# Marks by ScalarE, all second-pass edge tiles between groups, paired groups, filling matmuls and table-by-table loads in a four-layer graph network

### Which function is being tuned?

```python
h = relu(layernorm(x));  W = zeros((1024, 1024)).at[src, dst].add(edge_weight)   # indices past the end are dropped
x = x + h @ W.T + bias0
h = relu(layernorm(x))                       # two SAGE layers, deg_inv = 1 / max(in-degree, 1)
g = relu(h @ W_self0 + mean_in(h) @ W_neigh0 + b0)
x = x + g @ W_self1 + mean_in(g) @ W_neigh1 + b1
h = relu(layernorm(x))                       # GCN with self loops, symmetric norm
x = x + relu(segment_sum((h @ W)[src] * norm, dst) + b)
h = relu(layernorm(x))                       # relational layer, 8 edge types, then a gate
u = h @ root + bias + sum_r(mean_in_of_type_r(h) @ weight[r])
z = concat([u, h]) @ w_gate + b_gate
x = x + tanh(u) * z + h * (1 - z)
```

### What was edited?

Each sum over the marks of a quad is preceded by four filling matmuls, into a bank that nothing reads. The second pass's edge tiles are spread over all places from the third root group to two places before the gate blocks, some places taking two. In that pass ScalarE makes the marks, as relu(1 - |column - destination|), in two passes over 128x128, in place of one comparison on VectorE. From the fourth block on, the first two groups of a block are interleaved part by part (PAIR_ORDER). The loads of the scattered tables wait for each table by itself. The split of the k = 6 table tile is ordered three node tiles earlier on VectorE, the last loads of gate weights come one step earlier, and the gate's own splits of its first block move from the end of the edge tiles to the front of the gate loop. The first cast waits for the keys.

```diff
--- before.py
+++ after.py
@@ -93,21 +93,36 @@
 
 
 
-FIRST_PASS, SECOND_PASS = PARTS * (REL + TILES * RELATIONS + 3), PARTS * (ROOT + 2)
-EDGE_AT = {}
+PLACES = PARTS * GATE_U + 1
+EDGE_AT = [[] for _ in range(PLACES + 2)]
 for _t in range(EDGE_TILES):
-    EDGE_AT[FIRST_PASS + _t * (PARTS * ROOT - FIRST_PASS) // EDGE_TILES] = _t
-    EDGE_AT[SECOND_PASS + _t] = EDGE_TILES + _t
-PLACES = max(EDGE_AT) + 2
-assert len(EDGE_AT) == 2 * EDGE_TILES and PLACES > PARTS * GATE_U
+    for _pass, _from, _to in ((0, PARTS * (REL + TILES * RELATIONS + 3), PARTS * ROOT), (1, PARTS * (ROOT + 2), PARTS * GATE_U - 2)):
+        EDGE_AT[_from + _t * (_to - _from) // EDGE_TILES].append(EDGE_TILES * _pass + _t)
+
+
+PAIRED = range(EDGE_GROUPS // TILES + 1, GATE_U // TILES)
+PAIR_ORDER = [(0, 0), (0, 1), (1, 0), (1, 1), (0, 2), (0, 3), (1, 2), (1, 3)]
+
+
+def part_at(place):
+
+    q, at = divmod(place, PARTS * TILES)
+    if q in PAIRED and at < len(PAIR_ORDER):
+        return TILES * q + PAIR_ORDER[at][0], PAIR_ORDER[at][1]
+    return divmod(place, PARTS)
+
+
+
+TAKE_AT = {_p + 1: part_at(_p)[0] for _p in range(PARTS * EDGE_GROUPS, PARTS * GATE_U) if part_at(_p)[1] == PARTS - 1}
 
 
 ADD_NO = {}
 for _p in range(PLACES):
-    if EDGE_AT.get(_p - 1, 0) % 2:
-        ADD_NO["edge", EDGE_AT[_p - 1] // 2] = len(ADD_NO) + 1
-    if _p % PARTS == 0 and ROOT < _p // PARTS <= GATE_X:
-        ADD_NO["root", _p // PARTS - 1] = len(ADD_NO) + 1
+    for _i in EDGE_AT[_p - 1]:
+        if _i % 2:
+            ADD_NO["edge", _i // 2] = len(ADD_NO) + 1
+    if ROOT <= TAKE_AT.get(_p, 0) < GATE_X:
+        ADD_NO["root", TAKE_AT[_p]] = len(ADD_NO) + 1
 assert len(ADD_NO) == 2 * PAIRS + GATE_X - ROOT
 
 
...
@@ -156,8 +171,8 @@
     q, n = divmod(group, TILES)
     if 2 <= n < 6 and part == 2 and q + 1 < len(BLOCKS):
         return [KF * (q + 1) + n - 2]
-    if n == 0 and 2 < q < len(BLOCKS) and part < 3 and group not in SUMS_AT:
-        return [KF * q + k for k in ([4], [5, 6], [7])[part]]
+    if n == 0 and 2 < q < len(BLOCKS) and group not in SUMS_AT:
+        return [KF * q + k for k in (([], [4], [5, 6], [7]) if q in PAIRED else ([4], [5, 6], [7], []))[part]]
     return []
 
 
...
@@ -598,20 +621,24 @@
                 if q == TILES // 2:
                     sp.dma_start(edge_tab.rearrange("(p c) o -> p (c o)", p=P), zeros[:, 0:EDGE_TILES + 4]).then_inc(edge_filled, 16)
 
-            def wait_quads(name, n):
-
-                counts_then = [sp.value_load(quads_to[0:1, i, n:n + 1], min_val=16, max_val=landed(i, QUADS)) for i in range(TABLES)]
+            def wait_quads(name, n, i):
+
+                count_then = sp.value_load(quads_to[0:1, i, n:n + 1], min_val=16, max_val=landed(i, QUADS))
+                sp.wait_ge(added[name][i], count_then)
+
+            def load_rows(k):
+
                 for i in range(TABLES):
-                    sp.wait_ge(added[name][i], counts_then[i])
+                    wait_quads("w", k, i)
+                    for half in range(2):
+                        j = 2 * k + half
+                        if j >= SLOTS and i == 0:
+                            sp.wait_ge(*wide_free(j - SLOTS))
+                        sp.dma_start(raw_part(j, 1 - i), wtab2[i][P * k:P * k + P, HALF * half:HALF * half + HALF]).then_inc(raw_in[slot(j)], 16)
 
             def load_wide(j):
                 if j >= SLOTS:
                     sp.wait_ge(*wide_free(j - SLOTS))
-                if j < EDGE_TABLE_TILES:
-                    k, half = divmod(j, 2)
-                    for i in range(TABLES):
...
@@ -626,12 +653,14 @@
                     sp.wait_ge(hot_used, BATCHES)
                     sp.wait_ge(to_stored, 16)
                 if a == 0:
-                    wait_quads("a", d)
+                    wait_quads("a", d, 0)
                 if a == 1 and d == 0:
                     sp.wait_ge(b11_added, TILES)
                 if a or d >= 2:
                     sp.wait_ge(sums_done, SUM_GROUPS * a + 2 * max(0, d - 1))
                 sp.dma_start(counts_raw[:, d % 2, :, :].rearrange("p s d -> p (s d)"), atab2[0][d]).then_inc(counts_in[d % 2], 16)
+                if a == 0:
+                    wait_quads("a", d, 1)
                 if a or d:
                     sp.wait_ge(counts_ready, TILES * a + d)
                 sp.dma_start(land[:, :, :].rearrange("p s d -> p (s d)"), atab2[1][d]).then_inc(land_in, 16)
...
@@ -755,7 +782,7 @@
                     cols = slice(HALF * half, HALF * half + HALF)
                     for ring, table, loaded in ((x3_rows, x3, x3_in), (stage, ztab, z_in)):
                         sp.dma_start(ring[0:ROWS[n], j % STAGE_SLOTS, :], table[P * n:P * n + ROWS[n], cols]).then_inc(loaded[j % STAGE_SLOTS], 16)
-                if j == TILES + 2:
+                if j == TILES + 1:
                     for k in range(4, KF):
                         load_wide(KF * (len(BLOCKS) - 1) + k)
             for n in range(TILES):
...
@@ -961,8 +988,15 @@
                 act.wait_ge(msg_in[i % MSG_SLOTS], 16 * (i // MSG_SLOTS + 1))
                 if i >= SPLIT_SLOTS:
                     act.wait_ge(summed, i - SPLIT_SLOTS + 1)
-                nc.scalar.activation(split[:, i % SPLIT_SLOTS, 0, :], msg[:, i % MSG_SLOTS, :], ACT.Copy,
-                                     scale=inv_r[:, t:t + 1]).then_inc(split_hi, 1)
+                hi, one = split[:, i % SPLIT_SLOTS, 0, :], one_hot[:, i % SPLIT_SLOTS, :]
+                if i < EDGE_TILES:
+                    nc.scalar.activation(hi, msg[:, i % MSG_SLOTS, :], ACT.Copy, scale=inv_r[:, t:t + 1]).then_inc(split_hi, 1)
+                    return
+
+                nc.scalar.activation(one, iota_r[:, :], ACT.Abs, bias=minus_dst[:, t:t + 1]).then_inc(marks_begun, 1)
+                nc.scalar.activation(hi, msg[:, i % MSG_SLOTS, :], ACT.Copy, scale=inv_r[:, t:t + 1])
+                act.wait_ge(marks_begun, i - EDGE_TILES + 1)
+                nc.scalar.activation(one, one.bitcast(FP32), ACT.Relu, scale=-1.0, bias=1.0).then_inc(split_hi, 1)
 
             def gate_terms(i):
                 half, n = divmod(i, TILES)
...
+                    split_msg_hi(i)
+                for j in (weight_prep(p) if group < GATE_U else ()):
                     split_wide_hi(j)
 
             for i in range(2 * TILES):
-                for j in (weights_at(GATE_U + i) if i else ()):
+                for j in weights_at(GATE_U + i):
                     split_wide_hi(j)
                 for p in range(PARTS * (GATE_U + i), PARTS * (GATE_U + i + 1)):
                     for t, c, f in TURN_AT.get(p, ()):
@@ -1054,8 +1088,14 @@
                     pe.wait_ge(row_ready, q)
                 mm(cast_bank[b][:, :], ones_f[:, :], diag[:, b, :, :].rearrange("p j c -> p (j c)"), True, True).then_inc(cast_done, 1)
 
+            def keep_busy():
+
+                for _ in range(FILL):
+                    mm(banks[2][:, :], ones_b[:, :], values[:, 0:512], True, True)
+
             def sum_equal(q, b):
 
+                keep_busy()
                 pe.wait_ge(same_ready, q + 3)
                 if not isinstance(q, int) or q:
                     pe.wait_ge(idx_ready, q + 1)
...
@@ -1201,6 +1241,8 @@
                 mm(bank[:, :], one_hot[:, i % SPLIT_SLOTS, :], split[:, i % SPLIT_SLOTS, 1, :], False, second == 1).then_inc(summed, 1)
 
             turn_edges()
+            pe.wait_ge(consts, 10)
+            pe.wait_ge(keys_ready, 1)
             cast(0, 0)
             with pe.Fori(0, LOOPED // 2) as i:
                 for b in range(2):
...
@@ -1238,9 +1280,10 @@
                         sum_places()
                     if p - 1 in HOT_AT:
                         count_batch(HOT_AT[p - 1])
-                    wide_group(group, [2 * part, 2 * part + 1])
-                if p in EDGE_AT:
-                    sum_edges(EDGE_AT[p])
+                    now, its_part = part_at(p)
+                    wide_group(now, [2 * its_part, 2 * its_part + 1])
+                for i in EDGE_AT[p]:
+                    sum_edges(i)
             for p in range(PARTS * GATE_U, PARTS * GROUPS):
                 group, part = divmod(p, PARTS)
                 for t, c, f in TURN_AT.get(p, ()):
...
@@ -1620,7 +1664,8 @@
                 t, at_slot = i % EDGE_TILES, i % SPLIT_SLOTS
                 if i >= SPLIT_SLOTS:
                     dve.wait_ge(summed, i - SPLIT_SLOTS + 1)
-                V.tensor_scalar(one_hot[:, at_slot, :], iota_r[:, :], dst_r[:, t:t + 1], None, ALU.is_equal)
+                if i < EDGE_TILES:
+                    V.tensor_scalar(one_hot[:, at_slot, :], iota_r[:, :], dst_r[:, t:t + 1], None, ALU.is_equal)
                 dve.wait_ge(split_hi, i + 1)
                 V.scalar_tensor_tensor(out=split[:, at_slot, 1, :], in0=msg[:, i % MSG_SLOTS, :], scalar=inv_r[:, t:t + 1],
                                        in1=split[:, at_slot, 0, :].bitcast(FP32), op0=ALU.mult, op1=ALU.subtract).then_inc(split_ready, 1)
@@ -1685,8 +1730,9 @@
```

(53 more changed lines are left out.)

### What does the profiler show before the change?

One profiled execution on the slowest core, in us unless ns is written; L12 is line 12 of the kernel. 1 busy time (PEld: TensorE's weight loads), 2 busy tenths in 40 slices (PEclk: granted clock), 3 DMA queues, 4 the chain that ended last, 5 costly groups with the idle time before them and its releaser, 6 DMA issues.

```text
span 2629.7 us, 31627 instructions
## 1 busy us (share of the span) xinstructions
PE 2515.6 (96%) x11598; PEld 1976.0 (75%) x11598; DVE 1260.9 (48%) x2433; ACT 782.0 (30%) x1372; POOL 1354.6 (52%) x1078
## 2 busy tenths in 40 slices
PE   6679799999999999999999999999999999999798
PEld 3248587887888878878788888878787888777586
DVE  7785768233332452463101001445454447777775
ACT  4551230211202122213111112333333334455442
POOL 6888888788777000001777200443443426566576
PEclk7569899999999999999999999999999999999799
DMA  6653532355412341363322223555555545567744
GB/s 207 173 124 57 127 33 33 63 126 125 72 33 63 126 155 58 142 206 124 123 80 80 80 79 110 174 161 160 163 161 161 164 132 170 153 201 207 184 132 123
DMA packets 186524, 331.74 MB, mean 126 GB/s; under 512 B 73080, under 2 KB 73960, under 8 KB 186374
## 3 DMA queue, kind: packets, MB, share of 16 engines
q1 hardware_dynamic: 102038, 236.92, 26.9%
q0 software_dynamic: 84160, 92.80, 18.1%
q10 hardware_dynamic: 176, 0.06, 0.0%
HBM read 241.10 MB, written 88.56 MB: 125 GB/s over the span
## 4 chain that ended last, share of the span: by engine, by line
PE 86%; DVE 8%; DMA 2%; issue 2%; ACT 1%; POOL 1%; DVEq 0%; SPq 0%; ACTq 0%; POOLq 0%
PE bank L1048 86%; DVE same L1348 2%; DMA land<-atab 1%; DVE wide L1475 1%; DVE partial L1449 1%; DMA raw<-in_L_gnn_weight 1%; DVE split L1625 1%; DVE acc L1609 1%; DVE acc L1522 1%; DVE before L1352 0%; DVE hT_lo L1466 0%; DMA msg<-ytab,row_r 0%; ACT diag L860 0%; ACT wide L908 0%; ACT key_row L868 0%
## 5 line engine op out<-in xcount | busy, mean ns | idle before, releaser
L1048 PE MATMUL bank<-wide,hT_hi 128*128 128x512 f32 (+1 forms) x5440 | 1705.7, 395 | 32.4 <-DVE wide L1475 27.7
L1048 PEld LDWEIGHTS bank<-wide,hT_hi 128*128 128x128 f32 (+1 forms) x5440 | 1002.3, 186 | 271.5 <-DVE wide L1475 20.7
L1048 PE MATMUL bank<-wide,hT_lo 128*128 128x512 f32 (+1 forms) x2720 | 1066.1, 392 | 0.0
L830 POOL DMA_INDIRECT msg<-ytab,row_r x352 | 404.3, 1149 | 619.4 <-DVE split L1625 374.6
L1048 PEld LDWEIGHTS bank<-wide,hT_lo 128*128 128x128 f32 (+1 forms) x2720 | 506.7, 186 | 118.8
L1475 DVE TENSOR_TENSOR wide<-raw,wide 128x512 fp32r<-128x512 f32 x272 | 186.8, 703 | 507.4 <-ACT wide L908 507.1
L920 ACT ACTIVATE stage<-bank 128x512 f32<-128x512 f32 (+1 forms) x180 | 107.7, 598 | 675.5 <-PE bank L1048 667.9
L964 ACT ACTIVATE split<-msg,inv_r 128x512 fp32r<-128x512 f32 x352 | 247.5, 719 | 167.1 <-PE bank L1048 145.5
L795 POOL DMA_INDIRECT atab<-cnt_a,idx x157 | 262.9, 1674 | 55.5 <-issue 55.2
L1609 DVE TENSOR_TENSOR acc<-bank,acc 128x512 f32 x176 | 121.7, 691 | 320.8 <-PE bank L1048 320.0
L1625 DVE SCALAR_TENSOR_TENSOR split<-msg,inv_r,split 128x512 fp32r<-128x512 f32 x352 | 262.3, 745 | 11.2 <-ACT split L964 11.0
(11 more groups left out here) (192 smaller groups left out, 1622.5 us busy)
## 6 DMA issues: line engine op xcount, KB each, us to landing
ytab<-stage SPq DMA_DIRECT2D x144, 256.0 KB, 2.5
raw<-in_L_gnn_weight SPq DMA_DIRECT2D x128, 256.0 KB, 5.2
counts_raw<-atab SPq DMA_DIRECT2D x30, 640.0 KB, 4.3
land<-atab SPq DMA_DIRECT2D x30, 640.0 KB
x<-acc SPq DMA_DIRECT2D x27, 512.0 KB, 4.9
atab<-zeros SPq DMA_DIRECT2D x20, 640.0 KB
wtab<-zeros SPq DMA_DIRECT2D x2, 4096.0 KB, 18.2
raw<-wtab SPq DMA_DIRECT2D x32, 256.0 KB, 4.0
```

The costliest lines, as they stand in the source:

```text
L830: pool.indirect_dma_start(out=msg[:, i % MSG_SLOTS, :], out_offset=None, in_=ytab[half], in_offset=bass.IndirectOffsetOnAxis(ap=row_r[:, t ...
L1048: return nc.tensor.matmul(o, l, r, start=start, stop=stop, **kw)
```

### How long did it take before?

| what | value |
|---|---|
| median of 3 runs | 2633.14 us (2630.36 to 2633.71) |
| the profiled execution, its span | 2631.51 us, 2629.7 us |
| TensorE matmul busy | 2515.6 us, 96% of the span |
| VectorE, ScalarE, GpSimd busy | 1260.9 us (48%), 782.0 us (30%), 1354.6 us (52%) |
| mean granted TensorE clock | 0.961 of full speed |

### Faster or slower?

Run time went down by 1.5%.

The changed kernel takes 2591.28 us (median of 4 runs, 2589.30 to 2593.45); the kernel before, beside it, 2632.39 us. The ratio is 0.9845, with a 95% interval of 0.9828 to 0.9862: about 41 us less. The profiled execution after has a span of 2587.5 us, TensorE busy 2500.3 us (97%), ScalarE 863.8 us, VectorE 1231.3 us, and a mean granted clock of 0.992.

What follows compares the result with a forecast made beforehand. With TensorE busy for 96% of the span, only its idle, low-clock or removable work counted. Terms -27 + 6 - 9 - 3 (the last net) = -33 us gave 2600 us, range 2584 to 2620.

Steps and rivals of the forecast that it cites:

- The edge tail: End of second edge pass: 24 leftover tiles taking 38.5 us would cost 11.1 us between groups, -27 us.
- +6 us of stalls: Second edge pass: with three slots some places, now holding up to two tiles, will stall, +6 us.
- +3 us ahead of the gate: Before the gate blocks: splitting four gate weights ahead of the turns costs perhaps 3 us.
- ScalarE as the price: Second edge pass: ScalarE, now making marks, needs 1.86 us a place against 1.94 us of TensorE.
- Paired groups, -3 us: Relation blocks: interleaving paired groups gives back about 3 us.
- The earlier gate loads, -3 us: Gate blocks: loading gate weights earlier gives back about 3 us.
- The start, -9 us: Marking and table passes: filling matmuls raise the 0.53 clock; last pass starts near 290 instead of 298.72, -9 us.

### Why was the prediction right in its result, and where its terms were off?

The time was predicted as 2600 us (2584 to 2620), faster; it measured 2591.28 us, 41 us less than before where 33 were forecast. The main cause, the largest single effect, is the pairing of groups: with it alone undone the kernel took 2609.48 us, 18.2 us more by the ratios. Undone in the same way, spreading the second pass's edge tiles is worth 11.6 us, the earlier gate loads 5.5 us and the filling matmuls 5.0 us. The last two lie within the 6 us by which a difference of two ratios is uncertain; their stretches, 9.9 and 8.8 us longer, show them. These four must not be read as shares of the 41: two of them act in the same stretch (the second edge pass gained 15.4 us, and lost 11.9 us without the spreading and 10.1 us without the pairs), and no run undid two at once. The split of the k = 6 table tile, placed earlier in VectorE's order, moved the last table pass forward by another 5.5 us; the traces show this, but no run undid it alone.

- **The edge tail, -27 us, with +6 us of stalls and +3 us ahead of the gate.** The tail is the 24 edge tiles that were left when the groups ran out; their matmuls were to run between the groups instead. The second edge pass took 333.5 us before and 318.1 us after, 15.4 us less where 18 were reckoned, but that this is near is luck: part of it belongs to the paired groups. Spreading by itself was worth 11.9 us there and not 21 (27 less 6): with one tile to a place again the tail took 35.7 us, the moved matmuls cost about 11 us, as reckoned, and the stalls were 12 us, not 6. The wait ahead of the gate is there, 3.0 us of TensorE waiting for the turned input behind four weight splits.
- **ScalarE as the price.** It was said that two passes for each mark would bring ScalarE near its limit (1.86 of 1.94 us a place) and, with three slots, make the stalls. This step failed as a cause: ScalarE was busy 80 us in 100, but with the marks made by VectorE again the second pass took the same 318.1 us and the kernel 2588.96 us. The Trainium skill's page "ScalarE: Activation LUTs", section "Table sets: the hidden batching unit", states that abs, relu and copy stand in every table set; this fits the traces, in which a mark's two passes and the copy between them start 0.31 and 0.61 us after each other, with no table load between them.
- **Paired groups, -3 us.** This is the term that was sized worst: 18.2 us. It was given no working of its own. Without pairs TensorE waits 27.9 us in 15 pieces for split weights, with them 11.5 us in 4. What was missed is, first, that a wait can also cost clock afterwards: after a wait of 3.06 us the granted clock was 0.77 for 5 us, and 18 matmuls ran in place of 23. At the start of that stretch it was 0.50, which is 1.2 GHz, the lower of TensorE's two levels; before the wait it was 1.00, 2.4 GHz. The Trainium skill's page "TensorE: Matmul & The Clock Gate", in Part 1, states that the gate passes all pulses or half of them and that idleness brings the half; this trace agrees, with 0.50 behind the wait and 1.00 ahead of it. Second, the pairs also gain in the second edge pass: leaving them out cost 10.1 us there, with 11.0 us of waits for split weights, while the kernel before waited only 2.5 us for them in that pass. That the fuller places make the difference, so that pairing is worth more once the tiles are spread, is argued: pairs were not undone with one tile to a place.
- **The earlier gate loads, -3 us.** Mis-sized too: with the loads one step later the gate blocks took 132.2 us, with the change 122.3 us, 9.9 us in the profiled executions and 5.5 us by the ratios. Before the change the chain of waits already ran through an output store, this load (4.89 us) and its split in the middle of the gate; the prediction did not read that stretch.
- **The start, -9 us.** The first store of the relation blocks came 6.0 us earlier. It was reckoned that filling matmuls raise the clock of the marking (the comparison of edges at the start) until the loads behind the last scatter become the limit. That mechanism is there: the clock rose from 0.53 to 0.85, the last table tile's sum came at 287.32 us, released by that load, and without filling it came at 293.84 us with no wait for a load. But filling is not what put the start ahead of the kernel before, where the sum came at 294.51 us. The first cast now waits for the keys (the first copy of a key row starts at 19.9 us and not at 14.5), which takes back most of the filling's gain: VectorE's first table sum came at 173.92 us for 175.63 before, and at 180.25 without filling. The rest of the 7.2 us at the last tile comes from the reordered split of the k = 6 tile, 5.5 us, which the prediction gave no term. It also had the scatters end where they did before, at 277.3; they ended at 281.0, as the first one started at 26.4 and not at 23.4. From there to the last pass at 291.5 us it took 10.5 us, where 12 were estimated.

So the range held in part by luck: two terms that were too hopeful (the stalls, the start) were outweighed by two that were too cautious (the pairs, the gate loads).

What stays open is the cause of the 12 us of stalls in the second pass. The trace has 6.3 us of them as TensorE's waits for split tiles. Too few slots for split tiles, or VectorE's adds coming late, would fit, and neither is shown: ScalarE waited for TensorE as often with one tile to a place, where TensorE did not stall, and a kernel with four slots had room for only four gather buffers, waited 103.3 us for gathers, and so could not show it.

### What carries over to other kernels?

On an engine that is busy 96% of the time, look for its short waits one by one: a wait of 3 us at the start of a block can be paid twice, once as idle time and once as a lower clock behind it (0.77 over the next 5 us here), and interleaving two groups at block starts gives the late weights time at no cost in work. Read each stretch of a chain before sizing a small part of a change: the load order in the gate was one line and worth as much as the filling matmuls, and one split placed two node tiles earlier in VectorE's order moved the work behind it 5.5 us forward. When several parts act in one stretch, undo them together too before adding up their worth. Work moved off a tail into a busy stretch costs its own time and also stalls, here 11 and 12 us of the tail's 36.

### What did the runs show of the hardware that was not expected?

Cheap extra matmuls pay where TensorE waits for others: four to a quad raised the granted clock from 0.55 to 0.85 in 66 to 132 us and took 6.1 us off a marking of 146 us, although VectorE was busy 50 of those 66 us either way. And the gathers need a long lead: with four buffers and not six (and one more slot for split tiles), the marks' waits for gathered rows rose from 11.6 us in 9 pieces to 103.3 us in 101, the longest 6.9 us in both, and the kernel took 31 us more.
